# Second layer's probabilities turned in blocks by VectorE and moved by DMA, in place of transposes on TensorE

## What was changed

For samples 0 to 12 VectorE transposes the 32x32 blocks of each group of four heads, from P into the score buffer S. Sixteen DMA transfers of 32 partitions x 512 elements (64 KB) each then put the rows of blocks at their partitions in P_T; eight are issued by the queue's engine (SP), eight by ScalarE. The transposes on TensorE and ScalarE's copies go for these samples. The apply matmuls read a head from P_T as four pieces of 32 columns. The score buffer is filled again only after the transfers. The last three samples keep the transposes. For the last sample the experts' outputs are weighted and added one after the other, starting from x3, in place of two weighings, a reduction over experts and an addition. The places of nearly all other pieces in the tables are changed by a few half-steps too.

```diff
+        def by_block(t):
+
+            return t[:, :, :].rearrange("p h c -> p (h c)").rearrange("p (b x) -> p b x", b=4)
+
+        def turned_blocks(m, g):
+
+            return by_block(m.S).rearrange("p b (h t) -> p h b t", t=32)[:, GROUP * g:GROUP * (g + 1), :, :]
+
...
+        TURNED_BY_PE = B - 3
...
-            "second.qkv": (5,), "second.scores": (9,), "second.P_T": (33, 40, 45, 48,), "second.P_v": (51,),
+            "second.qkv": (5,), "second.scores": (9,), "second.P_v": (48,), "second.out": (49,), "second.xn_T": (55,),
-            "second.k": (3,), "second.exp": (12, 19, 22, 23,), "second.P_T": (37, 43, 47, 48,), "second.P_v": (51,),
+            "second.k": (3,), "second.exp": (11, 17, 22, 23,), "second.move": (35, 36, 37, 38, 39, 40, 41, 42,),
...
+            "second.turn": (26, 30, 31, 32,), "second.x3": (48,), "second.logits": (58,), "second.gate": (61,),
...
-            "second.normalise": (63, 64, 73, 76,), "before.normalise": (72, 73, 76, 77,), "finish.x_bo": (50,),
+            "second.normalise": (34, 35, 56, 62,), "before.normalise": (67, 72, 73, 75,), "finish.x_bo": (40,),
...
+            def move_P1_blocks(p):
+                m = second_layer[0]
+                turned, moved = by_block(m.S), by_block(m.P_T)
+                sp.wait_ge(P1_blocks_turned, GROUPS * (p + 1))
+                for a in (0, 1):
+                    for k in range(4):
+                        sp.dma_start(moved[32 * k:32 * k + 32, a, :], turned[32 * a:32 * a + 32, k, :]).then_inc(P1_blocks_moved, 16)
...
-            def apply_transposed(out, u, m, head):
+            def apply_transposed(out, u, m, head, blocks=False):
 
 
                 for g in range(GROUPS):
                     for j in range(GROUP):
                         a = P * g + 32 * j
-                        last = mm(out[32 * j:32 * j + 32, 0:P], u[:, a:a + 32], m[:, head(g, j), :],
+                        h = head(g, j)
+                        moving = by_block(m)[:, :, 32 * h:32 * h + 32] if blocks else m[:, h, :]
+                        last = mm(out[32 * j:32 * j + 32, 0:P], u[:, a:a + 32], moving,
                                   start=(g == 0), stop=(g == GROUPS - 1))
                 return last
 
...
-            def transpose_P1(p, g, last, end):
+            def transpose_P1(p, g, end):
                 pe.wait_ge(P1_ready, GROUPS * p + g + 1)
                 if end:
                     pass
                 elif g >= 2:
-                    pe.wait_ge(P1_T_copied, GROUPS * p + g - 1)
-                elif last:
+                    pe.wait_ge(P1_T_copied, GROUPS * (p - TURNED_BY_PE) + g - 1)
+                else:
                     pe.wait_ge(scores1_copied, GROUPS * p + g + 3)
-                else:
-                    pe.wait_ge(exp0_done, GROUPS * (p + 3) + g + 1)
                 for j in range(GROUP):
                     made = turn(P_T_bank(g, end)[:, P * j:P * (j + 1)], second_layer[end].P[:, GROUP * g + j, :], ident)
                 made.then_inc(P1_T_ready, 1)
 
-            def apply_P1(p, end):
+            def apply_P1(p, last, end):
                 m = second_layer[end]
-                pe.wait_ge(P1_T_copied, GROUPS * p + GROUPS)
+                if last:
+                    pe.wait_ge(P1_T_copied, GROUPS * (p - TURNED_BY_PE) + GROUPS)
+                else:
+                    pe.wait_ge(P1_blocks_moved, 256 * p + 256)
                 if end:
                     pe.wait_ge(v_end_copied, 1)
-                apply_transposed(second_bank(end), m.v, m.P_T, lambda g, j: GROUP * g + j).then_inc(X1T_ready, 1)
+                apply_transposed(second_bank(end), m.v, m.P_T, lambda g, j: GROUP * g + j, blocks=not last).then_inc(X1T_ready, 1)
 
...
-                if h in at["second.P_T"]:
+                if not last and h in at["second.move"]:
+                    i = at["second.move"].index(h)
+                    a, k = 2 + i // 4, i % 4
+                    turned, moved = by_block(m.S), by_block(m.P_T)
+                    if i == 0:
+                        act.wait_ge(P1_blocks_turned, GROUPS * (p + 1))
+                    act.dma_start(moved[32 * k:32 * k + 32, a, :], turned[32 * a:32 * a + 32, k, :]).then_inc(P1_blocks_moved, 16)
+                if last and h in at["second.P_T"]:
                     g = at["second.P_T"].index(h)
-                    act.wait_ge(P1_T_ready, GROUPS * p + g + 1)
+                    act.wait_ge(P1_T_ready, GROUPS * (p - TURNED_BY_PE) + g + 1)
...
+                if not last and h in at["second.turn"]:
+                    g = at["second.turn"].index(h)
+                    if g == 0:
+                        dve.wait_ge(exp1_done, GROUPS * p + GROUPS)
+                    dve.wait_ge(P1_ready, GROUPS * p + g + 1)
+                    v.transpose(out=turned_blocks(m, g), in_=group(m.P, g).rearrange("p h (b t) -> p h b t", t=32)).then_inc(P1_blocks_turned, 1)
...
-                    v.tensor_tensor(m.weighted[:, 4 * i:4 * i + 4, :], by(down1_bank(i, end)[:, :], P),
-                                    across(combine[k][:, 4 * i:4 * i + 4], P), ALU.mult).then_inc(down_weighted, 1)
-                if h in at["second.sum"]:
+                    if end:
+                        for e in range(4 * i, 4 * i + 4):
+                            if e:
+                                dve.wait_ge(end_added, e)
+                            v.scalar_tensor_tensor(out=m.weighted[:, e, :], in0=down1_bank(i, end)[:, P * (e - 4 * i):P * (e - 4 * i + 1)],
+                                                   scalar=combine[k][:, e:e + 1], in1=m.weighted[:, e - 1, :] if e else m.x3[:],
+                                                   op0=ALU.mult, op1=ALU.add).then_inc(end_added, 1)
+                    else:
+                        v.tensor_tensor(m.weighted[:, 4 * i:4 * i + 4, :], by(down1_bank(i, end)[:, :], P),
+                                        across(combine[k][:, 4 * i:4 * i + 4], P), ALU.mult).then_inc(down_weighted, 1)
+                if not end and h in at["second.sum"]:
                     dve.wait_ge(down_weighted, 2 * p + 2)
                     v.tensor_reduce(m.moe[:], m.weighted[:, :, :].rearrange("p e c -> p c e"), AX.X, ALU.add).then_inc(moe_ready, 1)
                     dve.wait_ge(moe_ready, p + 1)
                     v.tensor_tensor(m.x3_moe[:], m.moe[:], m.x3[:], ALU.add).then_inc(x3_moe_ready, 1)
                 if h in at["second.x4"]:
-                    dve.wait_ge(x3_moe_ready, p + 1)
+                    if end:
+                        dve.wait_ge(end_added, E1N)
+                    else:
+                        dve.wait_ge(x3_moe_ready, p + 1)
                     dve.wait_ge(down1_ready, 3 * p + 3)
                     if not end:
                         wait_prior(dve, out_stored, 16 * p)
-                    v.tensor_tensor(m.x4[:], down1_bank(2, end)[:, 0:P], m.x3_moe[:], ALU.add).then_inc(x4_ready, 1)
+                    so_far = m.weighted[:, E1N - 1, :] if end else m.x3_moe[:]
+                    v.tensor_tensor(m.x4[:], down1_bank(2, end)[:, 0:P], so_far, ALU.add).then_inc(x4_ready, 1)
...
+                    elif last and p > TURNED_BY_PE:
+                        pool.wait_ge(exp1_done, GROUPS * p)
                     else:
-                        wait_prior(pool, exp1_done, GROUPS * p)
+                        wait_prior(pool, P1_blocks_moved, 256 * p)
```

More of the change, by code:

```diff
@@ L178, in build @@
         P1_T_ready, P1_T_copied = sem("P1_T_ready"), sem("P1_T_copied")
+        P1_blocks_turned, P1_blocks_moved = sem("P1_blocks_turned"), sem("P1_blocks_moved")
         X1T_ready, X1T_copied, proj1_ready, x3_ready = sem("X1T_ready"), sem("X1T_copied"), sem("proj1_ready"), sem("x3_ready")
         up1_ready, relu_done, hidden1_ready = sem("up1_ready"), sem("relu_done"), sem("hidden1_ready")
-        down1_ready, down_weighted = sem("down1_ready"), sem("down_weighted")
+        down1_ready, down_weighted, end_added = sem("down1_ready"), sem("down_weighted"), sem("end_added")
         moe_ready, x3_moe_ready = sem("moe_ready"), sem("x3_moe_ready")
@@ L336, in build @@
         PE_AT = {
[L337 to L341, removed]
@@ L342, in build @@
-            "second.qkv": (5,), "second.scores": (9,), "second.P_T": (33, 40, 45, 48,), "second.P_v": (51,),
-            "second.out": (53,), "second.xn_T": (59,), "second.logits": (62,), "second.up": (62, 67, 68,),
-            "second.down": (71, 72, 73,),
+            "core.Av_turned": (7,), "before.x_T": (10,), "before.qkv": (13,), "before.scores": (23,),
+            "before.A_T": (44, 48, 50, 63,), "before.colsum_T": (68,), "before.scale": (73,),
+            "before.gram": (73, 74, 75, 76, 77, 79,), "finish.u_E": (1, 5, 9, 23,), "finish.u_turned": (3, 7, 11,),
@@ L345, in build @@
+            "finish.out": (25,), "finish.xn_T": (33,), "finish.logits": (35,), "finish.up_gate": (36, 47,),
+            "finish.up_linear": (41, 65,), "finish.up_shared": (68,), "finish.down": (76,), "second.x_T": (3,),
```

(48 more changed lines are left out.)

## The program it belongs to

```python
scores = jnp.einsum('bhqd,bhkd->bhqk', q, k) / jnp.sqrt(jnp.float32(D_K))
scores = jnp.where(mask[:, None, :, :], scores, NEG_INF)
attn = jax.nn.softmax(scores, axis=-1)          # 16 heads of 128 x 128
x = jnp.einsum('bhqk,bhkd->bhqd', attn, v)
...
hidden = jnp.square(jax.nn.relu(jnp.einsum('nd,ehd->neh', xf, w1)))
expert_out = jnp.einsum('neh,edh->ned', hidden, w2)
moe_out = jnp.einsum('ned,ne->nd', expert_out, we).reshape(Bx, Tx, Dx)
...
return moe_out + shared
```

## Baseline

| what | value |
|---|---|
| time, median of 3 | 1094.74 us (1094.65 to 1095.57) |
| the profiled execution's own time | 1095.59 us |
| its span in the profile | 1093.8 us |
| TensorE (PE) busy | 1069.4 us, 98% |
| VectorE (DVE) busy | 807.5 us, 74% |
| ScalarE (ACT) busy | 691.2 us, 63% |
| GpSimd (POOL) busy | 344.9 us, 32% |
| DMA | mean 17 GB/s |
| chain that ended last | PE 95%, DVE 2% |
| transposes of the probabilities, line 870, layer_bank | 240 instructions, 36.7 us |

### Profiler output for the unedited kernel

The page is one execution under the profiler, slowest core; times in us unless marked ns, Lnnn a source line. Parts: engine busy times, 40 slices in busy tenths (PEclk is TensorE's granted clock), DMA queues, the critical chain, the costliest instruction groups (busy, mean ns, idle before and its releaser), DMA issues.

```text
span 1093.8 us, 30602 instructions
## 1 busy us (share of the span) xinstructions
PE 1069.4 (98%) x11070; PEld 1012.5 (93%) x11070; DVE 807.5 (74%) x2401; ACT 691.2 (63%) x2148; POOL 344.9 (32%) x523
## 2 busy tenths in 40 slices
PE   7999999999999999999999999999999999999896
PEld 6999999998999989999998999999899998999685
DVE  4457578687777868788787777868777786877665
ACT  4747494865839477493856749486583947747433
POOL 3202331433433243242324323242333324313322
PEclk9999999999999999999999999999999999999988
DMA  4000000000000000000000000000000000000000
GB/s 159 9 11 16 11 10 23 12 22 13 19 2 10 19 13 19 12 17 6 10 19 13 19 7 6 22 10 19 13 19 5 8 22 8 19 6 24 4 1 6
DMA packets 31916, 18.15 MB, mean 17 GB/s; under 512 B 6016, under 2 KB 31616, under 8 KB 31744
## 3 DMA queue, kind: packets, MB, share of 16 engines
q1 hardware_dynamic: 31872, 17.56, 5.6%
HBM read 16.38 MB, written 1.17 MB: 16 GB/s over the span
## 4 chain that ended last, share of the span: by engine, by line
PE 95%; DVE 2%; ACT 1%; POOL 1%; DMA 0%; issue 0%; SPq 0%; POOLq 0%; DVEq 0%; ACTq 0%
PE core_bank L605 27%; PE core_bank L607 26%; PE layer_bank L617 7%; PE pre_bank L693 5%; PE layer_bank L763 3%; PE layer_bank L890 3%; PE layer_bank L776 3%; PE layer_bank L903 3%; PE layer_bank L870 3%; PE layer_bank L786 2%; PE pre_bank L669 2%; PE layer_bank L658 2%; PE pre_bank L857 1%; ACT A L977 1%; PE core_bank L938 1%; PE layer_bank L749 0%
## 5 line engine op out<-in xcount | busy, mean ns | idle before, releaser
L607 PE MATMUL core_bank<-F,EE 128*128 128x128 f32 x2560 | 338.3, 275 | 0.6 <-DVE F L1103 0.6
L607 PEld LDWEIGHTS core_bank<-F,EE 128*128 128x128 f32 x2560 | 312.5, 192 | 1.7 <-DVE F L1103 0.8
L605 PE MATMUL core_bank<-E_work 128*128 128x128 f32 x2048 | 273.2, 277 | 0.0
L605 PEld LDWEIGHTS core_bank<-E_work 128*128 128x128 f32 x2048 | 249.1, 192 | 14.7 <-issue 14.4
L967 ACT ACTIVATE EE<-core_bank 128x512 f32<-128x512 f32 x320 | 192.2, 618 | 51.2 <-PE core_bank L605 48.2
L1103 DVE SCALAR_TENSOR_TENSOR F<-E_work,core_bank 128x512 f32<-128x512 f32 x256 | 171.3, 675 | 69.4 <-ACT EE L967 67.5
L971 ACT ACTIVATE E_work<-core_bank 128x512 f32<-128x512 f32 x256 | 153.2, 616 | 22.7 <-PE core_bank L607 20.6
L971 ACT ACTIVATE E_last<-core_bank 128x512 f32<-128x512 f32 x64 | 38.2, 597 | 130.6 <-PE core_bank L607 130.4
L1431 POOL TENSOR_TENSOR A<-A,rinv 128x512 f32<-128x512 f32 x64 | 65.9, 1039 | 156.2 <-DVE rinv L1133 156.2
L977 ACT ACTIVATE P<-S,negmax 128x128 f32<-128x128 f32 x240 | 92.7, 392 | 4.6 <-DVE negmax L1348 4.6
L1160 DVE SCALAR_TENSOR_TENSOR E_first<-pre_bank,neg_scale,packed 128x128 f32<-128x128 f32 x244 | 71.3, 344 | 18.0 <-PE pre_bank L693 16.1
(11 more groups left out here) (276 smaller groups left out, 2132.8 us busy)
## 6 DMA issues: line engine op xcount, KB each, us to landing
combine_spread<-combine_dram SPq DMA_DIRECT2D x30, 256.0 KB, 3.8
packed<-weights_dram SPq DMA_DIRECT2D x1, 3577.0 KB, 11.6
x_pre<-x_dram SPq DMA_DIRECT2D x16, 64.0 KB, 1.8
ctxT_pre<-ctxT_dram SPq DMA_DIRECT2D x16, 64.0 KB, 1.8
x_post<-x_dram SPq DMA_DIRECT2D x16, 64.0 KB, 1.9
ctxT_post<-ctxT_dram SPq DMA_DIRECT2D x15, 64.0 KB, 1.9
combine_dram<-combineT SPq DMA_DIRECT2D x60, 2.0 KB, 1.4
out_dram<-x SPq DMA_DIRECT2D x15, 64.0 KB, 1.6
```

The lines of the kernel that those rows point to most:

```text
L605: last = mm(out, src[:, hd, :], src[:, hd, :], start=True, stop=True)
L607: last = mm(out, EE[:, hd, :], F[:, hd, :], start=True, stop=True)
```

## Expected

The prediction took TensorE to bound the kernel where the change acts: 1094.7 - 31.2 (transposes) - 0.8 (end) = 1062.7 us. With 1 us for new waits it forecast 1063.7 us, range 1060.5 to 1074.

## Measured

New time over old: 0.9877, so faster.

| | before | changed |
|---|---|---|
| time, median of 4 runs | 1095.15 us (1094.65 to 1097.02) | 1082.46 us (1081.56 to 1083.69) |
| ratio | 1 | 0.9877, 95% interval 0.9865 to 0.9889 |
| span of the profiled execution | 1093.8 us | 1079.8 us |

The account below looks back on a forecast made before the run.

Parts of the forecast that it names:

- TensorE bounds the body, and less work on it shortens the body: Steady body: TensorE busy for all 62.90 us, so the body shortens by what leaves TensorE while other engines stay hidden.
- The 16 transposes are worth 2.40 us per body, 31.2 us in all: Second layer's probability transposes on TensorE: removing 2.40 us per body in thirteen samples saves 31.2 us.
- 1 us in all is enough for small new waits: Whole kernel: an allowance of 1 us for small new waits, raising 1062.7 us to 1063.7 us.
- What is added lies on engines with room, so it stays hidden: Body: VectorE gets 2.7 us against 14.2 us idle; ScalarE loses four copies and gets eight DMA issues.
- The moves land in time, and the apply matmuls cost the same in four pieces: Second attention: 64 KB moves land in 1.8 us, about 4.7 us available after last issue; four-piece reads cost nothing.
- The end saves 0.8 us: Last sample's end: eight accumulating steps leave about 2.1 us in place of a 2.9 us VectorE chain, 0.8 us saved.
- The rival, VectorE standing for GpSimd's normalisations: Thirteen bodies: VectorE's transposes wait for GpSimd, TensorE waits 4.2 us, net 1.8 us more per body, 1117 us; slower 0.07.

## Afterwards

### Why the direction was right and the size wrong

Two things caused the shortfall: the removed transposes were priced at 2.40 us per body where 1.75 us could be gained, and the eight DMA issues on ScalarE, priced at nothing, cost about 0.6 us per body. A body is one steady round of the pipeline, one sample long: 64.72 us before and 63.78 us after the change. Thirteen bodies carry the change.

- **TensorE bounds the body, and less work on it shortens the body.** Right. With the 16 transposes gone the body went from 64.72 to 63.78 us, and the time from 1095.15 to 1082.46 us. TensorE is busy for 63.73 us of the new body.
- **The 16 transposes are worth 2.40 us per body, 31.2 us in all.** This step failed. 2.40 us is four groups of 0.60 us as the trace draws them, and the busy time of this one line counts them in full, though the next matmul already runs in their last part: it starts 0.43 us after a group does, and start to start, 16 transposes take 1.75 us. That is 13 x 0.65 = 8.4 us too much. With the transposes and copies simply left out of the kernel before, the body fell by 1.34 us only, and the time to 1078.04 us; with the places of the changed kernel, and again nothing in their stead, the body fell by 1.53 us, and the time to 1073.91 us.
- **1 us in all is enough for small new waits.** Too little. Between 1.75 and 1.53 us lie 0.22 us per body, 2.9 us in all. With the new places alone and the transposes kept, the body was already 0.15 us longer (64.87 us), though the time, 1096.36 us, stayed that of the kernel before as it ran beside it, 1096.0 us. What makes the other 0.07 us was not traced.
- **What is added lies on engines with room, so it stays hidden.** Right for VectorE: with its block transposes and without the moves the body was 63.19 us, as without both. Wrong for ScalarE, and this is the second step that failed. The prediction set eight DMA issues against four saved copies and gave the issues no time. Each holds ScalarE for 0.52 to 0.61 us in its instruction order, 4.5 us within 5.4 us, just where it owes TensorE the core's copies and the gate's tanh. The tanh came 0.7 us later, VectorE's pass behind it (act_g) waited 0.54 us for it, a later pass (hiddenT) came late too, and TensorE lost twice 0.3 us, once for each. With ScalarE's eight moves left out and the other eight kept the body was 63.17 us and the time 1072.90 us; with them it is 63.78 us and 1082.46 us. That is 13 x 0.61 = 7.9 us in the bodies; the other 1.6 us lie outside them and have no cause shown. With the issues moved behind the tanh the kernel took 1081.65 us and the body 63.97 us: the tanh was in time, but ScalarE stood idle for 1.09 us ahead of a copy of the core, behind two issues, and TensorE waited 0.3 us for the exponentials behind it and 0.4 us for hiddenT. All sixteen transfers with none issued by ScalarE were not run, so a share of their traffic in this cost is not measured by itself; the late instructions of ScalarE are those behind an issue.
- **The moves land in time, and the apply matmuls cost the same in four pieces.** Right. The last move of ScalarE was issued at 412.67 us and takes 2.0 us, the last of the queue's engine ended its issue at 413.60 us and takes 2.2 us from its start; the apply starts at 416.51 us. Its 480 matmuls were busy for 16.2 us before and after.
- **The end saves 0.8 us.** Nearly right: 3.59 us in place of 4.25 us from the first eight down matmuls to the end, 0.7 us saved. The eight steps take 0.36 us each and 0.39 us from start to start.
- **The rival, VectorE standing for GpSimd's normalisations.** It did not come: two of them ran from 404.95 us for 2.04 us with the block transposes behind, and these cost the body nothing.

Per body, 2.40 us were forecast. Less 0.65 for the price, 0.22 for the new places and other waits, and 0.59 for the moves (the body with all sixteen moves, 63.78 us, against 63.19 us with none), 0.94 us stay, the measured gain; the 0.22 is a remainder, so the sum closes by construction. Over the kernel 13 x 0.94 = 12.2 us and the 0.7 us of the end make 12.9 us, where 12.7 us were measured.

### What to carry to other kernels

On a full TensorE price an instruction by the start of the next one, not by its duration or by the busy time of its line alone: in a pipelined stream those include moments in which the next instruction already runs. Even that price is an upper bound, as removed work may have covered a wait: one of 0.3 us came up when the transposes were left out of the kernel before. A DMA issue on a compute engine is an instruction of that engine and needs a price, here 0.56 us, although the engine's busy time leaves it out; look at how much of it falls into one stretch, and whether the engine owes anything to the bottleneck there. An engine with 22 us to spare in a body of 64 us can still be late within five.

### What the runs showed of the hardware that was not expected

- A hardware DMA issue of 32 rows of 2 KB took ScalarE's queue 515 to 636 ns (median 555) between 280 and 860 us.
- Eight such issues in a row took the queue's engine, in a steady body, 5.70 us, 0.71 us each, while ScalarE issued eight too, and 5.03 us, 0.63 us each, in the kernel in which ScalarE issued none.
- ScalarE's queue could begin an issue while an instruction of ScalarE was still running (in the kernel with the issues behind the tanh, at 407.63 us, while the tanh ran until 407.98 us), but two issues in a row, 1.26 us, left ScalarE idle for 1.09 us.
- VectorE's transpose of 32x32 blocks over 128x512 float32 with a strided output took 682 ns, as its other passes of that size (675 to 678 ns).
- A short wait of TensorE cost more than its length here: after the 0.2 us before the up projection its eight matmuls took 0.99 us to the next group in place of 0.89 us.
- After the same idle time of 2.66 us TensorE ran at a granted clock of 0.50 (1.2 GHz) in the profile of the kernel before and at 1.00 (2.4 GHz) in that of the changed kernel: eight matmuls took 2.05 and 1.14 us, and the stretch from this idle time to the end of the first eight down matmuls 7.35 and 5.83 us. A microsecond or two between two profiles can be this alone.
